# Graph layers: the attention passes' denominators in one PSUM bank, the builds' row of numbers in the freed bank

**Trace summary.** The page is one execution under the profiler, slowest core; times in us unless marked ns, Lnnn a source line. Parts: engine busy times, 40 slices in busy tenths (PEclk is TensorE's granted clock), DMA queues, the critical chain, the costliest instruction groups (busy, mean ns, idle before and its releaser), DMA issues. The chain is left out here.

```text
span 5738.5 us, 103900 instructions
## 1 busy us (share of the span) xinstructions
PE 3026.3 (53%) x15482; PEld 2374.8 (41%) x15483; DVE 2857.6 (50%) x9679; ACT 817.2 (14%) x1685; POOL 3949.1 (69%) x4098
## 2 busy tenths in 40 slices
PE   3666666667333333653333335333333556666667
PEld 2444445444333333433333334333333434445555
DVE  5777777765333333433333335333333546565656
ACT  3222222214000000110000003000000322222220
POOL 3777777721777777657777775777777577777772
PEclk8777777779555655775565657655656655555555
DMA  3222222214222222432222222222222211111111
GB/s 91 54 54 54 53 54 53 54 34 176 56 56 56 56 56 56 154 118 56 56 56 56 56 55 84 56 56 56 56 56 56 52 30 30 30 30 30 30 30 34
DMA packets 283259, 334.74 MB, mean 58 GB/s; under 512 B 163225, under 2 KB 202343, under 8 KB 282663
## 3 DMA queue, kind: packets, MB, share of 16 engines
q0 software_dynamic: 130816, 244.32, 18.1%
q1 hardware_dynamic: 142646, 83.05, 4.7%
q10 hardware_dynamic: 9216, 2.38, 0.2%
HBM read 259.48 MB, written 67.79 MB: 57 GB/s over the span
## 5 line engine op out<-in xcount | busy, mean ns | idle before, releaser
L819 PE MATMUL ps<-s_mat,rows 128*128 128x128 f32 x4992 | 1156.3, 422 | 1777.2 <-DMA rows<-tab_rel,idx_slot 1170.3
L652 POOL DMA_INDIRECT rows<-tab_gat,idx_slot x1664 | 1653.8, 994 | 625.2 <-issue 572.3
L652 POOL DMA_INDIRECT rows<-tab_rel,idx_slot x1616 | 1524.7, 944 | 770.5 <-issue 764.4
L819 PEld LDWEIGHTS ps<-s_mat,rows 128*128 128x128 f32 x4992 | 1063.5, 322 | 1874.2 <-issue 1771.9
L833 DVE TENSOR_TENSOR acc<-acc,ps 128x128 f32 x2496 | 720.0, 288 | 1847.3 <-PE ps L819 1479.3
L652 POOL DMA_INDIRECT rows<-tab_typ,idx_slot x808 | 762.4, 944 | 290.0 <-issue 288.5
L1487 ACT ACTIVATE g_dist<-ps,neg_p 128x512 f32<-128x512 f32 x416 | 285.8, 687 | 1462.8 <-PE ps L1432 1397.5
L826 DVE TENSOR_TENSOR s_mat<-ps,dst_rel 128x512 f32<-128x512 f32 x624 | 423.3, 684 | 40.0 <-ACT acc L948 28.4
L739 PE MATMUL ps<-s_mat,g_weighted 128*128 128x128 f32 x1792 | 439.2, 422 | 0.0
L739 PEld LDWEIGHTS ps<-s_mat,g_weighted 128*128 128x128 f32 x1792 | 376.2, 310 | 94.0 <-issue 94.0
L702 DVE TENSOR_SCALAR s_mat<-iota,dst_rel 128x128 f32<-128x128 f32 x1600 | 364.3, 290 | 0.0
(11 more groups left out here) (201 smaller groups left out, 2972.2 us busy)
## 6 DMA issues: line engine op xcount, KB each, us to landing
rows<-tab_rel ACTq DMA_DIRECT2D x3072, 0.5 KB
rows<-tab_rel SPq DMA_DIRECT2D x3072, 0.5 KB
rows<-tab_gat,idx_slot POOLq DMA_INDIRECT x1664
rows<-tab_rel,idx_slot POOLq DMA_INDIRECT x1616
tab_rel<-p_stage SPq DMA_DIRECT2D x50, 512.0 KB
tab_rel<-s_stage SPq DMA_DIRECT2D x50, 512.0 KB, 3.0
rows<-tab_typ SPq DMA_DIRECT2D x1536, 0.5 KB
rows<-tab_typ ACTq DMA_DIRECT2D x1536, 0.5 KB
```

Source lines behind the costliest of these rows:

```text
L652: nc.gpsimd.indirect_dma_start(out=rows[:, j, 0:width], out_offset=None, in_=table[:, :], in_offset=bass.IndirectOffsetOnAxis(ap=idx_slot[ ...
L819: last = nc.tensor.matmul(ps[:, j % 2, k * P:(k + 1) * P], rows[:, j * QT + k, 0:D], s_mat[:, j % 2, k, :], start=True, stop=True)
```

**Old kernel.**

| what | value |
|---|---|
| median of three runs | 5741.85 us |
| the profiled execution / its span | 5740.39 us / 5738.5 us |
| GpSimd busy | 3949.1 us, 69% |
| VectorE busy | 2857.6 us, 50% |
| TensorE matmuls busy | 3026.3 us, 53% |
| ScalarE busy | 817.2 us, 14% |
| first attention pass, 400 to 700 us | GpSimd 230.82 us, VectorE 231.18 us, TensorE 205.36 us of 300 |
| second attention pass, 4700 to 5000 us | GpSimd 228.69 us, VectorE 179.88 us, TensorE 196.88 us of 300 |

**Task.**

```python
h = x @ W                                     # 4 heads, 32 (layer 0) or 16 (layer 3) columns each
e = leaky_relu(a_src[src] + a_dst[dst], 0.2)
m = segment_max(e, dst, N)
expe = exp(e - m[dst])
denom = segment_sum(expe, dst, N)             # layer 0: sums of their own ("split")
out = segment_sum(h[src] * expe / denom[dst], dst, N)
```

**Modification.** All denominators of the first attention pass go to bank 2, so TensorE waits, ahead of the denominator matmuls of a quad, until VectorE has added those of the quad before. Bank 3 gets a copy of the row of numbers at the start of each attention pass, and the builds read it there instead of in SBUF.

```diff
@@ build_s
-                last = nc.vector.tensor_scalar(s_mat[:, slot, k, :], iota[:, :],
+                last = nc.vector.tensor_scalar(s_mat[:, slot, k, :], ps[:, 3, 0:P],
                                                dst_rel[:, bass.ds(g * QT + k, 1)], None, ALU.is_equal)
@@ v_make, the last group alone
-                            s_mat[:, j % 2, :, :], iota[:, :].unsqueeze(1).to_broadcast([P, QT, P]),
+                            s_mat[:, j % 2, :, :], ps[:, 3, 0:P].unsqueeze(1).to_broadcast([P, QT, P]),
@@ v_add
-                        return nc.vector.tensor_tensor(at, at, ps[0:H, 2 + j % 2, k * P:(k + 1) * P], ALU.add)
+                        return nc.vector.tensor_tensor(at, at, ps[0:H, 2, k * P:(k + 1) * P], ALU.add)
...
-                            nc.vector.tensor_tensor(at, at, ps[0:H, 2 + j % 2, :], ALU.add).then_inc(added, QT)
+                            nc.vector.tensor_tensor(at, at, ps[0:H, 2, :], ALU.add).then_inc(added, QT)
@@ p_quad, the last round alone
                         if split:
-                            last = into_quad(ps[0:H, 2 + j % 2, :], lambda k: e_e[:, b, j * QT + k, :],
+                            pe.wait_ge(added, n * NT + 2 * QT + (G * NC + j) * QT)
+                            last = into_quad(ps[0:H, 2, :], lambda k: e_e[:, b, j * QT + k, :],
                                              lambda k: s_mat[:, j % 2, k, :], offs)
@@ p_quad
                     if split:
+                        pe.wait_ge(added, n * NT + 2 * QT + (G * NC + j) * QT)
                         for k in range(QT):
-                            last = nc.tensor.matmul(ps[0:H, 2 + j % 2, k * P:(k + 1) * P],
+                            last = nc.tensor.matmul(ps[0:H, 2, k * P:(k + 1) * P],
                                                     e_e[:, b, j * QT + k, :], s_mat[:, j % 2, k, :], start=True,
                                                     stop=True)
@@ start of an attention pass, VectorE
+                        nc.vector.tensor_copy(ps[:, 3, 0:P], iota[:, :]).then_inc(c["counted"], 1)
+                        dve.wait_ge(c["counted"], 1)
```

More of the change, by code:

```diff
@@ L1275, in gat_pass @@
                 c = {nm: sem(f"g{g}_{nm}") for nm in
-                     ("link", "mod_link", "sum_link", "rows_used", *(["acc_added"] if split else []), "mod_ready",
+                     ("counted", "link", "mod_link", "sum_link", "rows_used", *(["acc_added"] if split else []), "mod_ready",
                       "spread_ready", "dist_ready", "st_ready", "lookups", "ad_used",
```

**Forecast.** GpSimd's back-to-back gathers were taken to bound the attention passes; about 69 us removed by the builds' move, less at most a few us back from the one bank, gave 5,676 us, range 5,655 to 5,706.

**After the run.** Change in run time: -0.6%.

The changed kernel takes 5706.99 us (median of 4 runs, 5706.17 to 5711.35) against 5742.11 us before (4 runs): a ratio of 0.994, 95% interval 0.9923 to 0.9957. It is faster by 35 us, about half of the 66 us forecast, and just outside the range.

What follows compares the result with a forecast made beforehand.

Steps and rivals of the forecast that it cites:

- gathers set the pace: Attention passes: GpSimd's indirect DMAs follow each other with about 0.34 us gap, almost no other wait; shorter gathers end passes sooner.
- The excess is 83 us: Both attention passes: 1664 gathers average 994 ns, against 944 ns where builds read PSUM, 0.050 us each, 83 us over all.
- five sixths of it, 69 us: Share of the 83 us put down to builds from SBUF holding GpSimd up; the change removes about 69 us.
- one gather of 1.84 us: Sample gather, 0.90 us over 944 ns, with four SBUF builds inside it for 0.88 us; builds seem to hold GpSimd.
- the second pass: Second attention pass: gains some 26 us in the strongest adverse case, where quads turn serial and the kernel takes about 5,944 us.
- the one bank costs nothing: Denominator matmuls, 1.87 us at worst, wait for the previous quad's adds, inside 6.2 us row waits; at most a few us back.
- builds from PSUM get longer off the path: VectorE in the attention passes: a build from PSUM may get a little longer, off the path; no size given.
- The new waiting: VectorE waiting added by the one denominator bank: 1 to 3 us per group, inside the 6.2 us it waits for rows.

**Why the prediction was right and where it went wrong.**

**Right: gathers set the pace.** That a gather in the attention passes delays the end by what it is delayed itself was forecast from GpSimd's missing waits, and holds for all kernels run. Changes against the kernel before, of the gathers' busy time on the page and of the span of the same execution, one execution each:

| builds read | weighting reads | gathers, mean ns | gathers, us | span, us |
|---|---|---|---|---|
| SBUF, denominators in one bank | SBUF | 997 | +4.9 | +8.7 |
| PSUM (the change) | SBUF | 976 | -29.4 | -29.0 |
| SBUF, denominators in one bank | PSUM | 960 | -57.0 | -52.6 |
| PSUM | PSUM | 947 | -77.6 | -75.8 |

By the medians, each against the kernel before timed with it, the four changes are +2, -35, -58 and -72 us: the kernels keep their order, and the profiled executions lie up to 11 us from the medians.

**Right: the excess is 83 us, and it can be taken away.** The estimate was 1664 gathers x (994 - 944) ns. With builds and weighting both reading one operand from PSUM, 77.6 us of it went.

**Wrong: five sixths of it, 69 us, were put down to the builds.** This is the term that failed. The builds from SBUF were worth 29.4 us in the traces and 35 us in the medians; the main cause of the missing half is that the weighting, the VectorE operation that stands right ahead of the builds, holds gathers as well, and more than the builds do. It multiplies two operands that both lie in SBUF. With one of them moved to PSUM and the builds left in SBUF the kernel took 5689.46 us, 1.0% below the kernel before; with both moved 5675.93 us, where the kernel before took 5747.87 us on the same chip. The passes whose gathers take 944 ns differ from the attention passes in two ways: their builds read PSUM, and they have no weighting. So the 50 ns between the two could not be given to the builds from that comparison.

**Where the reading of the trace went wrong.** The forecast rested on one gather of 1.84 us, 0.90 us over the usual 0.94, beside four builds of 0.88 us in all, and took the likeness of 0.90 and 0.88 for cause. The same stretch, 532 to 540 us of the kernel before, has the line that was passed over:

```profile
533.58 0.67 DVE L1519 TENSOR_TENSOR g_weighted<-rows,g_e_e 128x512 f32<-128x512 f32 x1
```

That gather started at 533.72, inside this weighting, which ended at 534.25. A gather held by a weighting alone ends some 0.83 us after it (in the changed kernel one ran from 557.05 to 558.52, and the weighting that held it ended at 557.69); this one would have ended at about 535.08 and taken 1.36 us. So by that measure 0.42 us of its 0.90 belong to the weighting and 0.48 us to the builds that followed without a gap. The kernel before also shows each part by itself, at 516 and at 525 us:

```profile
516.19 0.68 DVE L1519 TENSOR_TENSOR g_weighted<-rows,g_e_e 128x512 f32<-128x512 f32 x1
...
516.66 1.02 POOL L652 DMA_INDIRECT rows<-tab_gat,idx_slot  x1 [0.30 <-issue]
516.79 0.94 DVE L702 TENSOR_SCALAR s_mat<-iota,dst_rel 128x128 f32<-128x128 f32 x4
...
525.66 0.87 DVE L702 TENSOR_SCALAR s_mat<-iota,dst_rel 128x128 f32<-128x128 f32 x4
525.73 1.31 POOL L652 DMA_INDIRECT rows<-tab_gat,idx_slot  x1 [0.31 <-issue]
```

The gather of 1.02 us ends 0.81 us after the weighting (516.87 to 517.68), and the builds that run in its body add nothing. The gather of 1.31 us starts as the weighting ends and just after a build began, and is held by the builds alone. The sample of 1.84 us was also a rare kind. In the first pass of the kernel before, a weighting held 137 gathers, and builds followed it without a gap each time: 110 of the gathers still ended 0.81 to 0.83 us after the weighting, and only 27, this one among them, ended later, 0.91 to 1.31 us after it. Of the 59.7 us that the gathers of this pass took beyond 944 ns each, 41.3 us are these holds as far as the weighting explains them, and 8.0 us what the builds behind it added to the 27. What decides whether a waiting gather goes ahead of the builds was not found.

**Why the two parts do not add up.** Moving the builds is worth 0.6% while the weighting reads SBUF and 0.25% (0.9899 to 0.9874) once it does not. In the traces the gathers lose 29.4 us by the builds alone, 57.0 by the weighting alone and 77.6 by both, 8.8 less than the sum. The 8.0 us by which builds prolonged holds that the weighting began fit this, as either edit takes them away; no run tries them apart.

The Trainium skill, SBUF — State Buffer, "SBUF: two separate sides", says that VectorE and GpSimd share one pair of SBUF ports as an exclusive lock, taken by a VectorE operation in a two-port mode, or by one with two SBUF inputs against a GpSimd operation that reads SBUF. The traces agree on the two inputs: with both in SBUF the weighting made a gather 1.47 us long, with one from PSUM 0.94 us. The builds read their row of numbers in SBUF and held gathers too, 994 ns on average, 976 ns once the builds had read PSUM instead; whether they ran in a two-port mode no run here shows. The same place says that whichever starts first gets the pair for its whole instruction; a gather's start in the trace is not enough for that, as the gather of 1.84 us had started before the builds and they still went ahead of it.

**Wrong: the second pass.** About 26 us were counted on from it, more than the whole excess there, 832 x (972 - 944) ns = 23.3 us; it gave 2.8 us. There the gather and VectorE keep step from group to group, and after the change the same collision comes back in nearly every group; gathers of over 1.54 us went from 4 before to 23, in 26 groups. One of them, from the changed kernel's timeline at 4889 us:

```profile
4889.58 0.21 DVE L1338 TENSOR_SCALAR g_edge<-g_edge 128x129 f32<-128x129 f32 x1
4889.59 1.56 POOL L652 DMA_INDIRECT rows<-tab_gat,idx_slot  x1 [0.30 <-issue]
4889.72 0.40 DVE L1519 TENSOR_TENSOR g_weighted<-rows,g_e_e 128x256 f32<-128x256 f32 x1
...
4890.05 0.27 DVE L1524 COPY g_weighted<-g_e_e 128x256 f32<-128x256 f32 x1
...
4890.26 1.11 DVE L702 TENSOR_SCALAR s_mat<-ps,dst_rel 128x128 f32<-128x128 f32 x4
```

It meets a mask step from SBUF at its start, is passed by the weighting and by the copy of the weights, which ends at 4890.32, and ends at 4891.15, again 0.83 us later. All 23 start during this mask step. With weighting and copy reading PSUM no gather of over 1.54 us is left. That the keeping in step is the reason for their number was read from the traces, not tried.

**Right: the one bank costs nothing, and builds from PSUM get longer off the path.** With the denominators in one bank and nothing else changed the time was 1.0001 of the kernel before. A build went from 290 to 337 ns, and VectorE had room for it in its waits for rows, 203.8 us before and 126.4 us after in the first pass. The new waiting had been put at 1 to 3 us per group: with the one bank alone TensorE waited 49.4 us ahead of the denominator matmuls in the 26 groups of the first pass, 1.9 us a group, but VectorE's waits for TensorE grew by 18.4 us only, 0.7 us a group.

**What to carry to other kernels.**

Where GpSimd issues indirect DMAs back to back, look at every VectorE operation that is running when a slow one starts, not only at the one whose length matches the delay, and subtract the undisturbed part to see which operation's end released it. Here an operation with two SBUF operands cost the gathers more than one that reads a single SBUF operand, and the free PSUM bank paid most when it held an operand of each. A matching pair of durations in one sample is a hypothesis: find one sample in which each suspect acts alone before a share of the total is given to it.

**What the runs showed of the hardware that was not expected.**

- A waiting gather can lose to VectorE's next operation: one that started 0.14 us into a weighting also sat through part of the builds behind it (1.84 us), as did 27 of the 137 that a weighting held in the first pass of the kernel before; another was passed by the weighting and a copy behind the mask step (1.56 us), one of 23 such gathers in the second pass of the changed kernel.
- A gather is sensitive at its start: held by a weighting alone, it ended 0.81 to 0.83 us after it (all 117 of the first pass of the changed kernel). A weighting that begins after the gather did seldom matters: of 112 such gathers there, 100 took 0.96 us or less.
- An operand in PSUM takes the hold away: of the gathers that started while builds ran and no weighting or copy of the weights did, 56 of 106 took over 1.0 us with the builds from SBUF, and none of 226 with the builds from PSUM.
- Reading one operand of the weighting from PSUM did not lengthen it (677 ns before, 675 ns after, in the first pass), while the plain copy of the weights in the second pass went from 290 to 414 ns and the builds from 290 to 337 ns.
